# Heads stage of a graph network: the row operations of the residual sum and of the layer norm are placed on other engines, with eight input buffers

## The edit

VectorE does `scale_y`, `add_shift` and `add`; GpSimd's block is gone. The norm is applied by ScalarE (`scale_on_act` computes -mean * inv on VectorE, `finish_on_act` applies scale and shift), with four slots for the norm's small tiles. x and y get eight buffers, every stage list runs over eight tiles per turn of the loop, and the order of VectorE's and ScalarE's lists is another.

```diff
@@ -1847,19 +1847,19 @@
         scale, shift, tmp = st.sb("scale", [P, KC]), st.sb("shift", [P, KC]), st.sb("tmp", [P, KC])
         diag = st.sb("diag", [P, 2, KC, P])
         scale_row, shift_row = st.sb("scale_row", [P, D]), st.sb("shift_row", [P, D])
-        xt, yt = st.slots(st.sb, "xt", 4, [P, D]), st.slots(st.sb, "yt", 4, [P, D])
+        xt, yt = st.slots(st.sb, "xt", 8, [P, D]), st.slots(st.sb, "yt", 8, [P, D])
         res, xT = st.slots(st.sb, "res", 2, [P, D]), Halves(st, "xT", [P, KC, P], 1)
         xf, xf_made = st.slots(st.sb, "xf", 2, [P, KC, P]), st.sem("xf_made")
         out, out_uv = st.sb("out", [P, D]), st.slots(st.sb, "out_uv", 2, [P, 2 * HEADS])
         p_row, p_out = st.slots(st.ps, "p_row", 2), st.ps("p_out")
         p_turn, p_uv = st.slots(st.ps, "p_turn", 2), st.slots(st.ps, "p_uv", 2)
         weights, moments, step, prep, spread = (st.sem(n) for n in ("weights", "moments", "step", "prep", "spread"))
-        x_in, y_in = st.slots(st.sem, "x_in", 4), st.slots(st.sem, "y_in", 4)
+        x_in, y_in = st.slots(st.sem, "x_in", 8), st.slots(st.sem, "y_in", 8)
         x_stored, uv_stored, out_stored = (st.slots(st.sem, "x_stored", 2), st.slots(st.sem, "uv_stored", 2),
                                            st.sem("out_stored"))
         scaled, shifted, summed, turned, product, out_made, uv_product, uv_made = (
             st.sem(n) for n in ("scaled", "shifted", "summed", "turned", "product", "out_made", "uv_product", "uv_made"))
-        norm = LayerNorm(nc, st, c, "norm")
+        norm = LayerNorm(nc, st, c, "norm", 4)
 
         with nc.Block() as block:
             @block.sync
@@ -1870,9 +1870,9 @@
                     .then_inc(weights, 16)
 
                 def load(t, s):
-                    wait(sp, summed, t - 3)
+                    wait(sp, summed, t - 7)
                     sp.dma_start(xt[s][:, :], rows(x1, t)).then_inc(x_in[s], 16)
-                    wait(sp, norm.made, t - 3)
+                    wait(sp, norm.made, t - 7)
                     sp.dma_start(yt[s][:, :], rows(y, t)).then_inc(y_in[s], 16)
 
                 def store_x(t, s):
@@ -1884,30 +1884,15 @@
                     sp.dma_start(rows(uv, t), out_uv[s % 2][:, :]).then_inc(uv_stored[s % 2], 16)
 
                 def store_out(t, s):
-                    if s == 0:
+                    if s % 4 == 0:
                         wait(sp, out_made, t + 4)
                         sp.dma_start(rows(wx, t), out[:, :]).then_inc(out_stored, 16)
 
-                over_tiles(sp, NT, 4, (0, load), (4, store_x), (6, store_uv), (7, store_out))
+                over_tiles(sp, NT, 8, (0, load), (4, store_x), (6, store_uv), (7, store_out))
                 for stored in (x_stored, uv_stored):
                     for s in range(2):
                         sp.wait_ge(stored[s], 16 * len(range(s, NT, 2)))
                 sp.wait_ge(out_stored, 16 * len(range(0, NT, 4)))
-
-            @block.gpsimd
-            def _(pool):
-                pool.wait_ge(prep, 3)
-
-                def shift(t, s):
-                    wait(pool, x_in[s], landed(t, s, 4))
-                    nc.gpsimd.tensor_tensor(xt[s][:, :], xt[s][:, :], shift_row[:, :], ALU.add).then_inc(shifted, 1)
-
-                def add(t, s):
-                    wait(pool, scaled, t + 1)
-                    wait(pool, shifted, t + 1)
-                    nc.gpsimd.tensor_tensor(yt[s][:, :], yt[s][:, :], xt[s][:, :], ALU.add).then_inc(summed, 1)
-
-                over_tiles(pool, NT, 4, (0, shift), (1, add))
 
             @block.vector
             def _(dve):
@@ -1933,23 +1918,27 @@
                 dve.wait_ge(prep, 3)
 
                 def rest(t, s):
-                    if s == 0:
+                    if s % 4 == 0:
                         wait(dve, xT.hi_made, t + 4)
                         wait(dve, product, t)
                         rest_of_blocks(nc, xT.lo[0][:, :, :], p_turn[0], xT.hi[0][:, :, :]).then_inc(xT.made, 4)
 
                 def scale_y(t, s):
-                    wait(dve, y_in[s], landed(t, s, 4))
+                    wait(dve, y_in[s], landed(t, s, 8))
                     nc.vector.tensor_tensor(yt[s][:, :], yt[s][:, :], scale_row[:, :], ALU.mult).then_inc(scaled, 1)
+
+                def add_shift(t, s):
+                    wait(dve, x_in[s], landed(t, s, 8))
+                    nc.vector.tensor_tensor(xt[s][:, :], xt[s][:, :], shift_row[:, :], ALU.add).then_inc(shifted, 1)
+
+                def add(t, s):
+                    wait(dve, scaled, t + 1)
+                    wait(dve, shifted, t + 1)
+                    nc.vector.tensor_tensor(yt[s][:, :], yt[s][:, :], xt[s][:, :], ALU.add).then_inc(summed, 1)
 
                 def norm_sums(t, s):
                     wait(dve, summed, t + 1)
-                    norm.sums(dve, yt[s][:, :], t, s % 2)
-
-                def norm_scale(t, s):
-                    wait(dve, turned, t - 1)
-                    wait(dve, x_stored[s % 2], landed(t, s % 2, 2) - 16)
-                    norm.scale(dve, res[s % 2][:, :], yt[s][:, :], t, s % 2)
+                    norm.sums(dve, yt[s][:, :], t, s % 4)
 
                 def evacuate_uv(t, s):
                     wait(dve, uv_product, t + 1)
@@ -1958,13 +1947,13 @@
                         .then_inc(uv_made, 1)
 
                 def evacuate(t, s):
-                    if s == 0:
+                    if s % 4 == 0:
                         wait(dve, product, t + 4)
                         wait(dve, out_stored, 4 * t)
                         nc.vector.tensor_tensor(out[:, :], p_out[:, :], bias[:, :], ALU.add).then_inc(out_made, 4)
 
-                over_tiles(dve, NT, 4, (1, norm_sums), (0, scale_y), (2, norm_scale), (4, evacuate_uv), (5, evacuate),
-                           (3, rest))
+                over_tiles(dve, NT, 8, (0, add_shift), (0, scale_y), (4, evacuate_uv), (0, add), (5, evacuate),
+                           (2, lambda t, s: norm.scale_on_act(dve, t, s % 4)), (0, norm_sums), (3, rest))
 
             @block.scalar
             def _(act):
@@ -1973,16 +1962,21 @@
                 act.wait_ge(step, 1)
                 nc.scalar.activation(tmp[:, :], tmp[:, :], ACT.Exp, scale=-0.5).then_inc(step, 1)
 
+                def norm_scale(t, s):
+                    wait(act, turned, t - 1)
+                    wait(act, x_stored[s % 2], landed(t, s % 2, 2) - 16)
+                    norm.finish_on_act(act, res[s % 2][:, :], yt[s][:, :], t, s % 4)
+
                 def copy_turned(t, s):
                     wait(act, turned, t + 1)
                     wait(act, uv_product, t - 1)
                     nc.scalar.copy(xf[s % 2][:, :, :], p_turn[s % 2][:, :].rearrange("p (k m) -> p k m", k=KC))\
                         .then_inc(xf_made, 1)
-                    if s == 0:
+                    if s % 4 == 0:
                         wait(act, product, t)
                         copy_blocks(nc, xT.hi[0][:, :, :], p_turn[0]).then_inc(xT.hi_made, 4)
 
-                over_tiles(act, NT, 4, (1, lambda t, s: norm.root(act, t, s % 2)), (3, copy_turned))
+                over_tiles(act, NT, 8, (3, copy_turned), (1, lambda t, s: norm.root(act, t, s % 4)), (2, norm_scale))
 
             @block.tensor
             def _(pe):
@@ -1997,7 +1991,7 @@
                 def turn(t, s):
                     wait(pe, norm.made, t + 1)
                     wait(pe, xf_made, t - 1)
-                    if s == 2:
+                    if s % 4 == 2:
                         wait(pe, xT.made, t + 2)
                     turn_blocks(nc, c, p_turn[s % 2], res[s % 2]).then_inc(turned, 1)
 
@@ -2010,12 +2004,12 @@
                     ins.then_inc(uv_product, 1)
 
                 def multiply(t, s):
-                    if s == 0:
+                    if s % 4 == 0:
                         wait(pe, xT.made, t + 4)
                         wait(pe, out_made, t)
                         multiply_halves(nc, p_out[:, :], xT, 0, range(KC), w_halves, range(KC)).then_inc(product, 4)
 
-                over_tiles(pe, NT, 4, (3, turn), (4, multiply_uv), (4, multiply))
+                over_tiles(pe, NT, 8, (3, turn), (4, multiply_uv), (4, multiply))
 
 
 class TurnedWeights:
```

## The program it belongs to

```python
# end of layer 1, with v = conv_out + h_attn + h
y = (v - mean0(v)) * rsqrt(var0(v) + 1e-5) * norm2_g + norm2_b
x = layernorm(x + y)                  # over the 512 features of a row
# start of layer 2
for h in range(8):
    Wx = x @ Ws[h] + Wb[h]
    s = Wx[v_tgt] @ a_w[h, :64] + Wx[v_src] @ a_w[h, 64:] + a_b[h]
```

## Where the time went without the edit

| | |
|---|---|
| time, median of 3 runs (lowest, highest) | 3880.26 us (3872.67, 3881.78) |
| the profiled execution: time, span | 3869.06 us, 3867.4 us |
| heads stage | about 2405 to 2745 us of the span, steady from 2440 to 2700 |
| 2560 to 2700 us: PE, PEld, DVE busy | 107.03, 95.40, 100.11 us of 140.00 |
| 2560 to 2700 us: ACT, POOL busy | 39.40, 99.05 us of 140.00 |
| 2560 to 2700 us: granted TensorE clock, DMA share, GB/s | 0.67, 0.75, 218 |

### Its profile

How to read it: one execution, slowest core, us unless ns; L and a number is a source line. 1 busy time by engine, 2 the same in 40 slices (tenths; PEclk the granted TensorE clock), 3 DMA queues, 4 the chain that set the end, 5 groups by cost and what they waited for, 6 DMA issues and landing times. The chain is left out here.

```text
span 3867.4 us, 61950 instructions
## 1 busy us (share of the span) xinstructions
PE 3342.1 (86%) x15228; PEld 2503.0 (65%) x15228; DVE 2606.6 (67%) x5789; ACT 1348.5 (35%) x3065; POOL 2115.8 (55%) x2380
## 2 busy tenths in 40 slices
PE   6999999939999799999677997677796769985998
PEld 4888888826666577777424886666585237751776
DVE  5333333339999599999814998677444668853898
ACT  0111111118999466666433111222112212221222
POOL 1111111156666499998744774777675657755332
PEclk9999999969999899999888998666798989998999
DMA  3333333355555344444386775677453879978898
GB/s 114 118 115 116 117 116 116 115 163 152 164 161 152 117 144 145 145 142 144 126 276 229 219 217 172 195 220 218 132 169 90 295 270 308 310 274 308 279 299 263
DMA packets 400003, 717.73 MB, mean 186 GB/s; under 512 B 101230, under 2 KB 103837, under 8 KB 399774
## 3 DMA queue, kind: packets, MB, share of 16 engines
q1 hardware_dynamic: 333610, 524.76, 41.8%
q0 software_dynamic: 66288, 191.78, 16.4%
HBM read 421.49 MB, written 294.76 MB: 185 GB/s over the span
## 5 line engine op out<-in xcount | busy, mean ns | idle before, releaser
L445 DVE TENSOR_TENSOR sort_res<-sort_p_out,sort_bias 128x512 f32<-128x512 f32 x158 | 109.3, 692 | 391.4 <-PE sort_p_out L242 391.4
L242 PE MATMUL sort_p_out<-sort_w_lo,sort_xT_hi 128*128 128x512 f32 x948 | 371.6, 392 | 0.0
L242 PE MATMUL sort_p_out<-sort_w_hi,sort_xT_hi 128*128 128x512 f32 x948 | 371.2, 392 | 0.0
L548 POOL CAST sort_pos_i<-sort_rank 125x1 int32 (+1 forms) x80 | 16.9, 212 | 571.6 <-DVE sort_rank L434 514.8
L242 PE MATMUL sort_p_out<-sort_w_hi,sort_xT_lo 128*128 128x512 f32 x948 | 271.7, 408 | 0.0
L242 PEld LDWEIGHTS sort_p_out<-sort_w_lo,sort_xT_hi 128*128 128x128 f32 x948 | 178.6, 188 | 40.6
L242 PEld LDWEIGHTS sort_p_out<-sort_w_hi,sort_xT_hi 128*128 128x128 f32 x948 | 178.5, 188 | 39.9
L520 ACT COPY sort_res<-sort_p_out 128x512 f32<-128x512 f32 x79 | 46.5, 588 | 416.3 <-PE sort_p_out L242 416.3
L242 PEld LDWEIGHTS sort_p_out<-sort_w_hi,sort_xT_lo 128*128 128x128 f32 x948 | 166.5, 189 | 26.4
L927 DVE COPY sums_res<-sums_p_sum 128x512 f32<-128x512 f32 x158 | 108.1, 690 | 89.1 <-DMA sums<-sums_res 66.9
L1908 POOL TENSOR_TENSOR heads_yt<-heads_yt,heads_xt 128x512 f32<-128x512 f32 x79 | 118.1, 1496 | 57.2 <-DVE heads_yt L1943 57.2
(11 more groups left out here) (468 smaller groups left out, 10800.7 us busy)
## 6 DMA issues: line engine op xcount, KB each, us to landing
sums<-sums_res SPq DMA_DIRECT2D x237, 256.0 KB, 4.5
from_src<-sort_res SPq DMA_DIRECT2D x79, 256.0 KB, 2.0
from_dst<-sort_res SPq DMA_DIRECT2D x79, 256.0 KB, 2.6
from_x<-sort_res SPq DMA_DIRECT2D x79, 256.0 KB, 2.0
sums<-messages_res SPq DMA_DIRECT2D x79, 256.0 KB, 2.1
update_fx<-from_x SPq DMA_DIRECT2D x79, 256.0 KB, 2.6
x<-update_res SPq DMA_DIRECT2D x79, 256.0 KB, 4.0
conv_xt<-x SPq DMA_DIRECT2D x79, 256.0 KB, 2.9
```

The lines of the kernel that those rows point to most:

```text
L242: ins = nc.tensor.matmul(out, x_half[:, i, :], w_half[:, j, :], start=n == 0, stop=n == len(products) - 1)
L445: nc.vector.tensor_tensor(res[n][s % 2][:, :], p_out[n][:, :], bias[n][:, :], ALU.add)\
```

## Forecast, written ahead of the run

Bound before by the VectorE-GpSimd handover, then by a new one-tile loop: multiply 5.0, waits 6.6, turns likely 6.4, together 18.0 us against 15.86 per four tiles. Over 19.5 groups that adds 42 us: 3920 us, 80% range 3862 to 3955.

## Timing with the edit

New time over old: 1.0225, so slower.

The changed kernel took 3967.59 us (median of 4 runs, 3963.1 to 3971.26) against 3881.02 us before (4 runs): a ratio of 1.0225, 95% interval 1.0203 to 1.0246. It is slower by 87 us.

The account below looks back on a forecast made before the run.

Parts of the forecast that it names:

- The old bound: Heads stage: GpSimd's add of x must wait for VectorE's scaling of y; this handover holds the kernel, GpSimd idle 57.2 us.
- The new loop: Heads stage: VectorE's shift, ScalarE's scaling, TensorE's turn and uv product, VectorE's evacuation form a one-tile loop; product to turn 2.0 us.
- The waits: TensorE waits 2.0 us for three of four tiles, once 0.6 more for the large evacuation; 6.6 us a group.
- The clock: TensorE's turn with uv takes 1.25 us at high clock, 2.46 at low; four take 5.0 to 8.6, likely 6.4.
- The strongest other way: TensorE's clock stays high as long idle stretches vanish: 14.1 us a group, 3846 us; faster by over 0.3% given 0.22.
- The buffers: Eight buffers for x and y bring loads forward, but no load is in the new loop; no size given.

## Review

### Why the prediction missed the size and had the loop

**What was forecast.** A slower kernel, 3920 us with a range of 3862 to 3955; it took 3967.59 us, 12.6 us above the range. The forecast loss was 40 us, the measured one 87.

**The old bound.** The prediction named the handover between VectorE and GpSimd as what held the stage. The traces bear out that sharing cost VectorE time: the scaling of y lasted 1.10 us on average beside GpSimd and 0.69 us without it. That the handover was what held the stage is not shown: without GpSimd, and without extra work on TensorE, no order that was tried beat the kernel before. The nearest, with the shift moved ahead on VectorE and the scaling ahead on ScalarE, took 3891.02 us against 3877.72.

**The new loop: right.** It said that VectorE now evacuates a tile's score product before it computes the next shift, so that TensorE waits for ScalarE's scaling after each of three tiles in four, and that one turned tile instead of two stands ready behind a multiply. This is the main cause of the measured outcome. With the shift alone moved ahead of that evacuation the kernel took 3900.23 us against 3872.19 before, so 28 us of loss were left of 87. The same order put into the kernel before, and nothing else, made it 35 us slower (3906.91 us). How long the loop is depends on the engine too: with the scaling back on VectorE, in the same place of the order, the kernel took 3914.74 us, 43 us of loss.

**The waits: right within 0.4 us.** Three waits of TensorE in a group of four tiles were sized at 2.6, 2.0 and 2.0 us, 6.6 together; one group of the trace has 2.70, 2.21 and 2.13, 7.04 together. The multiply was sized at 5.0 us and took 4.76.

**The clock: the step that failed.** The four turns with their score products were put at "5.0 to 8.6, likely 6.4" us, as though most of them kept the high clock. One group of the trace had one at 1.25 us and three at about 2.46, 8.64 together, the end of that range; between 2440 and 2700 us, 14 of 51 score products ran wholly at the high clock, against 40 of 66 before. The 8.64 are 2.2 us above the forecast 6.4, and that group, at 20.44 us, is 2.4 us longer than the forecast 18.0: so this term is nearly all of the miss, some 44 of 48 us over 19.5 groups. The prediction took the clock for an uncertainty on top of the loop. It was the loop's other half: in the kernel before, two turns with their score products followed the multiply back to back, at the high clock; in the changed kernel only one did, and in that group the turn behind the first wait of 2.70 us ran at the low clock already, as did all that followed until well into the next multiply. With four extra matmuls in each of the three waits, whose results nothing reads, the waits stayed as long as they were (6.99 against 7.04 us a group), the clock went from 0.59 to 0.94 and the kernel to 3870.63 us, level with before (3872.19 us; ratio 0.9997, 0.9987 to 1.0007). So the order lays TensorE idle for 7 us in each group and the clock falls with it; shortening the waits (the moved shift, at a clock of still 0.60) took 59 of the 87 us off, raising the clock with the waits as long as they were took all of it off.

The Trainium skill, TensorE: Matmul & The Clock Gate, in its part 1 on the clock gate, gives the clock two levels, 1.2 and 2.4 GHz. The trace agrees: a turn with its score product took about 1.25 or about 2.46 us, with few between.

**The strongest other way: half right.** It said that at the high clock a group would take 14.1 us and the kernel 3846. The runs came near that clock only with extra matmuls, and then a group took 15.04 us where read and 15.8 on average: multiply and turns fell about as sized (2.89 and 5.16 us against 2.5 and 5.0), and the waits were 6.99 us against 6.6. It rested on TensorE's long idle stretches vanishing, and they did not: the longest went only from 2.92 to 2.70 us in the groups read, and their sum grew from 4.63 to 7.04.

**The buffers.** The prediction held that no load is in the loop. Nothing in the waits of the trace after ends on a load of x or y, and the changed kernel with the shift alone moved, eight buffers kept, recovered 59 of the 87 us. What eight buffers do alone was not tried.

### What to carry to other kernels

An engine that works through its list in order ties everything behind a wait to that wait: look, in the order of each list, for a path that goes out to another engine and comes back within one iteration, and put the instruction that feeds the others ahead of the one that waits for them; here one instruction of 0.15 us moved past one wait was worth 59 us, and the same tie stood a second time in ScalarE's list, where undoing it took the rest from 28 to 13 us. Do not carry the clock of the kernel before over to a change that moves TensorE's waits, even where the sum of its work stays the same: here three waits of a group instead of two went with 0.59 instead of 0.67, so work the term at both clocks and let both stand in the range. Three shorter waits, with the norm's scaling back on VectorE, went with 0.67 again. Busy time shows neither: TensorE, VectorE and the DMA engines were all further from full after the change than before.

### What the hardware showed that was not expected

- Waits of 2.1 to 2.7 us, none longer, with 1.25 to 2.5 us of work between them, went with a low clock from the first wait until well into the next multiply, in most groups. In the kernel before, a turn behind a wait of 1.7 us still ran at the high clock (2568.51 us).
- Work that computes nothing of use took away the whole loss of 87 us: three times four matmuls of 512 columns a group took the granted clock from 0.59 to 0.94.
- The same four matmuls in two waits of a group instead of three gave the kernel before 7 us, at a clock of 0.78 instead of 0.67. That the clock is worth less there because TensorE's work stands outside the loop that holds the period fits this, but was not shown.
